# Scaling the attention probabilities of a head pair in two halves

## What was changed

The one reciprocal of all eight row sums and the eight scalings behind it become two parts of four. Each part waits for its own exponentials, takes a reciprocal of four sums, waits for it, and scales four tiles. The tiles of the first part have 512, 512, 384 and 128 columns, those of the second 384, 128, 256 and 256. The first part stands in VectorE's program behind q's lower half and ahead of the copy of turn group 4; the second where the whole stood. Turn group 0 waits for both, as it waited for the whole.

```diff
                     if c == 0:
-                        pe.wait_ge(s_n, n + 1)
+                        pe.wait_ge(s_n, 2 * n + 2)
...
-                def invert(b, k):
+                def scale(b, k, half):
                     n, ring = PAIRS * b + k, k % 2
-                    dve.wait_ge(s_e, 8 * n + 8)
-                    nc.vector.reciprocal(inv[:, ring], total[:, ring]).then_inc(s_inv, 1)
-
-                def scale(b, k):
-                    n, ring = PAIRS * b + k, k % 2
-                    dve.wait_ge(s_inv, n + 1)
-                    for o, (u, i) in enumerate(SHIFTS):
+                    part = slice(4 * half, 4 * half + 4)
+                    dve.wait_ge(s_e, 8 * n + 4 * half + 4)
+                    nc.vector.reciprocal(inv[:, ring, part], total[:, ring, part]).then_inc(s_inv, 1)
+                    dve.wait_ge(s_inv, 2 * n + half + 1)
+                    for o in range(4 * half, 4 * half + 4):
+                        u, i = SHIFTS[o]
                         tile = prob[:, ring, u, PROB_AT[i]:PROB_AT[i] + P * (i + 1)]
                         ins = nc.vector.tensor_scalar(tile, tile, inv[:, ring, o:o + 1], None, ALU.mult)
                     ins.then_inc(s_n, 1)
...
                     if "P" in work:
                         q_low(b, k + 1)
+                    if "S" in work:
+                        scale(b, k, 0)
                     if "T" in work:
                         turn_copy(b, k - 1, 4)
...
                     if "S" in work:
-                        invert(b, k)
-                        scale(b, k)
+                        scale(b, k, 1)
```

## What the kernel has to compute

```python
def _L0_attn_ref(x, w_qkv, w_out, b_out):
    q, k, v = (to_heads(t) for t in jnp.split(x @ w_qkv, 3, axis=-1))
    sim = jnp.einsum('bhid,bhjd->bhij', q * SCALE, k)
    sim = sim + rel[None, :, :] * slopes
    sim = jnp.where(causal, mask_value, sim)
    attn = jax.nn.softmax(sim, axis=-1)
    out = jnp.einsum('bhij,bhjd->bhid', attn, v)
    return out.transpose(0, 2, 1, 3).reshape(b, n, HEADS * DIM_HEAD) @ w_out + b_out
...
x = x + 0.5 * _L0_ffn_ref(_layernorm(x), ...)
x = x + _L0_attn_ref(_layernorm(x), ...)
x = x + 0.5 * _L0_ffn_ref(_layernorm(x), ...)
x = x + 0.5 * _L1_ffn_ref(_layernorm(x), ...)
x = x + _L1_attn_ref(_layernorm(x), ...)
x = x + 0.5 * _L1_ffn_ref(_layernorm(x), ...)
```

## Where the time went without the edit

| what | value |
|---|---|
| time, median of 3 | 2072.56 us |
| profiled execution | 2074.7 us, span 2072.9 us |
| TensorE busy | 1894.8 us (91%) |
| VectorE busy | 1743.4 us (84%) |
| ScalarE busy | 1446.3 us (70%) |
| one slot, 704.18 to 713.95 us, wall | 9.77 us |
| busy in it: TensorE, VectorE, ScalarE | 9.77, 9.01, 7.93 us |
| granted TensorE clock in it | 1.00 |
| VectorE idle ahead of q's lower half | 92.4 us in 123 waits, for ScalarE's copy of q's high half |
| TensorE waiting at the scores for k's lower half | 7.0 us in 16 waits |

### Profiler output for the unedited kernel

How to read it: one execution, slowest core, us unless ns; L and a number is a source line. 1 busy time by engine, 2 the same in 40 slices (tenths; PEclk the granted TensorE clock), 3 DMA queues, 4 the chain that set the end, 5 groups by cost and what they waited for, 6 DMA issues and landing times. The chain is left out here.

```text
span 2072.9 us, 44846 instructions
## 1 busy us (share of the span) xinstructions
PE 1894.8 (91%) x13339; PEld 1480.8 (71%) x13339; DVE 1743.4 (84%) x5153; ACT 1446.3 (70%) x3803; POOL 151.4 (7%) x132
## 2 busy tenths in 40 slices
PE   4989899999999999969997797999999999999599
PEld 3877777777777777748876475677777777777377
DVE  6877889999999999967774698989999998999587
ACT  3547377778777778745571686778777787787487
POOL 0012300000000000000030430000000000000043
PEclk9999999999999999989998799999999999999799
DMA  2002100000000000000021230000000000000032
GB/s 68 1 7 78 37 12 4 8 8 3 10 8 3 11 6 5 1 21 1 1 61 33 66 98 26 12 4 8 11 3 8 8 3 11 6 5 1 11 112 82
DMA packets 69109, 44.72 MB, mean 22 GB/s; under 512 B 9449, under 2 KB 61793, under 8 KB 68961
## 3 DMA queue, kind: packets, MB, share of 16 engines
q1 hardware_dynamic: 68960, 43.17, 7.3%
HBM read 32.58 MB, written 2.10 MB: 17 GB/s over the span
## 5 line engine op out<-in xcount | busy, mean ns | idle before, releaser
L452 ACT ACTIVATE a_prob<-a_prob,a_neg_max 128x512 f32<-128x512 f32 (+3 forms) x1024 | 571.6, 562 | 251.3 <-DVE a_neg_max L528 251.3
L528 DVE CUSTOM_DVE_ANT_0 a_prob<-bank,a_rel 128x512 f32<-128x512 f32 (+3 forms) x1024 | 430.5, 486 | 13.1 <-issue 12.2
L376 PE MATMUL bank<-ident,a_prob 128*128 128x128 f32 x2560 | 374.9, 277 | 18.9 <-DVE a_prob L557 8.0
L376 PEld LDWEIGHTS bank<-ident,a_prob 128*128 128x128 f32 x2560 | 290.7, 141 | 108.5 <-ACT a_pt L457 44.5
L557 DVE TENSOR_SCALAR a_prob<-a_prob,a_inv 128x512 f32<-128x512 f32 (+3 forms) x1024 | 314.8, 382 | 4.5
L393 PE MATMUL bank<-a_pt,a_v 128*64 128x512 f32 (+3 forms) x2048 | 303.9, 439 | 0.0
L393 PEld LDWEIGHTS bank<-a_pt,a_v 128*64 128x64 f32 x2048 | 135.9, 136 | 152.7 <-issue 119.1
L457 ACT COPY a_pt<-bank 128x512 f32<-128x512 f32 x384 | 218.3, 569 | 4.8 <-PE bank L376 4.8
L452 ACT ACTIVATION_READ_ACCUMULATOR a_prob<-a_prob,a_neg_max 128x1 f32 x1024 | 198.5, 194 | 0.0
L337 PE MATMUL bank<-a_k_pair,a_q_pair 64*128 64x128 f32 (+3 forms) x1024 | 181.2, 347 | 10.0 <-DVE a_k_pair L544 7.0
L535 DVE COPY a_pt<-bank 128x512 f32<-128x512 f32 x256 | 175.0, 684 | 6.2 <-PE bank L376 6.2
(11 more groups left out here) (287 smaller groups left out, 3706.3 us busy)
## 6 DMA issues: line engine op xcount, KB each, us to landing
t_w<-in_L_ffn_w SPq DMA_DIRECT2D x64, 256.0 KB, 3.9
early<-in_L_ffn_w SPq DMA_DIRECT2D x32, 256.0 KB, 2.9
a_xt_seq<-pair_hi SPq DMA_DIRECT2D x64, 64.0 KB, 1.8
a_xt_seq<-pair_lo SPq DMA_DIRECT2D x64, 64.0 KB, 1.9
x_tokens<-in_L_attn_x SPq DMA_DIRECT2D x4, 512.0 KB, 7.2
out<-x_tokens SPq DMA_DIRECT2D x8, 256.0 KB, 2.4
early<-in_L_attn_w_qkv SPq DMA_DIRECT2D x2, 512.0 KB, 4.5
a_wo<-in_L_attn_w_out SPq DMA_DIRECT2D x2, 512.0 KB, 4.5
```

The source lines that it names most:

```text
L376: ins = pe.transpose(turn_to[c][:, col:col + P], prob[:, ring, u, src:src + P], ident[:])
L452: nc.scalar.activation(tile, tile, ACT.Exp, bias=neg_max[:, ring, o:o + 1], scale=-1.0, accum_out=total[:, ring, o:o + 1]).then_inc(s_e, 1)
L528: nc.vector.tensor_tensor_reduce(out=prob[:, ring, u, at:at + size], in0=score_at(u, i), in1=rel[:, T - size:T], scale=-slope, scalar=-MAS ...
```

## Expected

The prediction took the loop of first shift, ScalarE up to q's copy and VectorE's queue to bound the slot; about 2072 us plus 30 us for the second reciprocal and about 10 us for later scores gave 2112 us, range 2098 to 2132.

## Timing with the edit

The edit cost 4.4% of the run time.

The changed kernel takes 2162.38 us (median of 4, 2161.32 to 2164.78), against 2072.42 us before in the same comparison: a ratio of 1.0435, 95% interval 1.0417 to 1.0453. The forecast was 2112 us with a range of 2098 to 2132 us, so the direction was right and the loss, 90 us, more than twice the 40 us forecast.

A forecast was written before the change was run, and what follows sets the result against it.

The forecast's parts named there:

- The loop that sets the slot: Attention slot: first shift, ScalarE up to q's copy (4.70 us), then VectorE's queue to the next shift (5.07 us); 9.77 us.
- the further 0.1 us that q's copy might slip: ScalarE: turn group 0 and its copy slip with the later scores, which may push q's copy by 0.1 us.
- The second reciprocal: VectorE's queue ahead of the scalings: adds 0.24 us, making a slot 10.01 us; 30 us over 123 to 128 slots.
- the delay of k's lower half: VectorE: first half pushes k's lower half 1.65 us back, next scores 0.75 us later; 0.05 to 0.1 us a slot.
- the sum: k's lower half ends 8.85 us after first shift; passes take 1.1 to 1.3 us; next shift at 10.0 to 10.2 us.

## Afterwards

### Why the loss was right in direction and less than half in size

A slot is the stretch from VectorE's first subtraction on the scores of one head pair (the first shift) to that of the next.

**The loop that sets the slot was read rightly before the change.** The argument was that VectorE runs from one pair's first shift to the next with a single wait, for q's copy, of fixed length, and that nothing added behind it can be absorbed. The traces bear it out: q's lower half starts 4.70 us after the first shift before and 4.71 us after, and its wait is 92.4 and 92.1 us in all; the further 0.1 us that q's copy might slip did not come. Four reciprocals added to the kernel before lengthened its slot in full, from 9.77 to 10.04 us.

**The second reciprocal was priced too high.** It was put at 0.24 us a slot, 30 us in all. With the halves side by side in the old place the ordinary slot takes 9.92 us instead of 9.77: 0.15 us, some 15 us over 104 slots. A reciprocal of four sums takes 0.17 us, one of eight 0.20.

**The main cause is the delay of k's lower half, and the step that failed is its price.** The prediction saw that the first half pushes k's lower half back and that the next pair's scores wait for it. It took the first shift at 10.0 to 10.2 us, hence 0.05 to 0.1 us a slot beyond VectorE's queue, about 10 us. The slot takes 10.45 us instead of 9.77, and moving the first half ahead makes up 0.52 us of each slot, 54 us over 104 slots. The way reads 8.72 us to the end of k's lower half (8.85 forecast), 0.24 us to the first score pass (none was forecast), and 1.49 us from there to the shift (1.1 to 1.3 forecast). In the last term, the final pass starts 0.90 us after the first, its two matmuls take 0.40 us, and another 0.19 us go by before VectorE starts. So the two handovers between the engines, 0.43 us together, are what the sum lacked. The first of them could have been read before the change. The forecast took its times from a slot in which the scores had time to spare, but TensorE's 16 waits for k's lower half (7.0 us) are in the same trace, and in 12 of them the first score pass starts 0.25 us after the end of k's lower half, as here (359.27 + 0.67 = 359.94):

```profile
359.27 0.67 DVE L544 TENSOR_TENSOR a_k_pair<-bank,a_k_pair 128x512 fp32r<-128x512 f32 x1
...
360.20 0.33 PE L337 MATMUL bank<-a_k_pair,a_q_pair 64*128 64x128 f32 x2 [0.46 <-DVE a_k_pair L544]
```

The last term was also short in the slot that was read: from the start of the scores (712.29) to the modelled end of the pass that the first shift needs (713.60) it is 1.31 us, without any handover. Not every handover costs as much: VectorE's instruction for q's lower half, which waits for ScalarE's copy, starts 0.03 us behind its end (708.85 to 708.88).

That this is the cause, and not the split or the place of the first half, three runs show. With the halves side by side behind k's lower half, VectorE's wait ahead of the first shift was gone, and the slot was 9.92 us. With the first half left ahead and only k's lower half and the addition to x drawn ahead of the copy of turn group 4 it was 9.89 us, and the kernel took 1.0156 of the time before instead of 1.0435, a loss of 33 us instead of 90. With the second half's reciprocal left out the slot did not shorten at all, 10.44 us: VectorE waited 0.68 us instead of 0.47.

The Trainium skill, in "Perfetto Trace Analysis" under "Summary: the profiler window per engine type", says that a TensorE record ends at an estimated time and that the passing on of a semaphore lies outside the records. The trace agrees: 0.24 us and 0.19 us lie between the records and inside none, the second behind an end that is modelled.

**A second loss was not in the prediction at all.** The slots that end a sequence took 16.4 us more, 182.1 against 165.7 us for 14. In 12 of them, 15.3 of the 16.4 us, VectorE turns back to the start of its loop. In every kernel with a reciprocal ahead of the last scalings it starts its first shift there 3.2 to 3.8 us after the end of that reciprocal. The scalings queued behind that reciprocal hide part of it: eight of them 2.50 us, four only 1.17 us. VectorE's idle time at a turn so went from 0.7 to 1.3 us to 2.0 to 2.3 us. In the changed kernel the scores come late there too, but the pass that the first shift needs had ended 1.4 to 2.0 us before it (0.19 us in an ordinary slot), and with the halves side by side, where the scores are in time, VectorE idles 2.0 to 2.2 us as well. Four added reciprocals ahead of the eight scalings, which make the loop as long as the change does, left it at 0.7 to 1.0 us. That the last wait decides is not fully shown, though. With the second half's reciprocal left out VectorE idled 1.5 to 1.7 us at the turns, its last wait with idle time lay ahead of the sequence's statistics, and the first shift came 4.1 to 4.4 us after it, not 3.2 to 3.8. What starts the stretch of idle time stays open.

Over the whole, 15 us for the reciprocal, 54 us for k's lower half and 16 us for the slots that end a sequence make 85 of 90 us. The rest, 4.6 us, lies in the first slots of each attention; its cause stays open. The clock does not explain the loss: in the ordinary slots the granted clock was 1.00 before and after, and its four falls at turns of the changed kernel left the slots there no longer than the others.

### What to carry to other kernels

Before moving work forward in an engine's queue, list what it moves back and which engine waits for each of those results; then price the way from such a result to the next use with both handovers, not by the records' lengths alone. Look for the handover's length in waits of the same kind in the trace that is at hand. Two engines in one loop can each be the limit: here VectorE's queue needed about 9.9 us and the way over the scores 10.45 us, so a shorter queue bought nothing in an ordinary slot. An order that keeps the first half early but hands out k's lower half ahead of the copy of turn group 4 removes the wait; it is still slower than no split, by 33 us: its ordinary slot is 0.12 us longer, with one reciprocal more, and its sequence-ending slots take 181.4 instead of 165.7 us.

### What the runs showed of the hardware that was not expected

At a turn of the loop over sequences VectorE stands idle, and how much of that shows goes with the work queued behind its last reciprocal. The view of the DMA queues has, for 681.9 to 682.6 us of the kernel before, one packet of the instruction queue; it starts 1.1 us after the end of the reciprocal (681.16):

```profile
q14 instruction: 1, 0.01, 4.9%
```

With the halves side by side it is the same between 699.3 and 700.1 us, 1.1 us after the end of the last reciprocal (698.81):

```profile
q14 instruction: 1, 0.01, 3.3%
```

The first shift follows the packet 2.3 and 2.1 us later (684.55 and 702.01). At each of the 12 turns of these two kernels and of the changed one such a packet starts 1.1 to 1.5 us after the end of the last reciprocal and 2.0 to 2.5 us ahead of the first shift. The view does not name the engine that a packet is for; that it is VectorE's is inferred from this place. The Trainium skill, in "Runtime: NRT & Kernel Launch" under "Instruction fetch mechanics", states that a taken branch to a page outside the fetched window makes the engine fetch that page by DMA before it can go on; the packets at the turns agree with that. The length is read from the traces: 3.2 to 3.8 us from the end of the last reciprocal to the first shift of the next turn, in the kernels that have a reciprocal there.

Four independent reciprocals of eight columns, added to the kernel before, started 0.08 us apart on average (0.33 us for all four) and lengthened the slot by 0.27 us, 0.07 us each. The second reciprocal of the split, for which the scalings behind it wait, cost the slot 0.15 us. Here a small instruction cost VectorE more where the next one waits for its result.
